# Output kept by token: the square sums by ScalarE's accumulation, the root applied in its copies, four transpositions back and one gate product

## The chip, the cores and the metric

The kernel runs on the 8 cores of one Trainium2 chip, one launch, no communication between the cores. The metric is device microseconds of the slowest core.

## The reference, cut to what matters

Each core takes 2 sequences of 256 tokens (512 tokens, four chunks of 128). Per head (16 of them, 128 channels each) there is a gated delta-rule attention; the change touches how its output `o` is normalized and gated, and the sums of squares of the keys and queries.

```python
q = _l2norm(q) * DK ** (-0.5)
k = _l2norm(k)
...
g2 = (hidden_states @ Wga @ Wgb).reshape(Bn, Tn, H, DV)
normed = o * jax.lax.rsqrt(jnp.mean(o * o, -1, keepdims=True) + EPS) * norm_w
o = normed * jax.nn.sigmoid(g2)
return o.reshape(Bn, Tn, H * DV) @ Wo
```

The kernel never divides `o` by the norm of q: since the output norm divides it out again, it adds |q|² times EPS (and a product of both epsilons) under the root instead. norm_w is multiplied into Wo, and the sigmoid is 0.5·(1 + tanh(g2/2)).

## The kernel before, in words

All data of the tokens stay on chip. The five instruction streams (PE, ACT, DVE, POOL, SP) are written out by hand, in the order in which each engine is to run them, with semaphores between them. `now(engine, unit, names)` waits for a step of the same head, `before(...)` for the same step of the head ahead of it, `older(...)` for the head two ahead. Nothing reorders an engine's stream: an instruction that waits holds all behind it.

A pipeline of 16 steps (`pipeline`) handles five heads at once. In step `a.h`, `step(a, b, c, d, e, p)` runs the six scan levels 1 to 32 (and 64, 128) of head `a`; the triangular inverse (`inv_m`, `inv_t`), the solve and the output product of head `b` = a−1; the projections, convolutions, gates, silu and squares of head `c` = a+1; the output norm and gate of head `d` = a−2; and the split of the weights of head `e` = a+2. The last step and what follows it have no `c`; there the output product `head_out` of the heads fills PE. Step 0 also runs the feed-forward part.

Where the output of head b goes in the kernel before (tile [channel, token], bank `bS`):

- PE `output` (L509 to 517) leaves o in `bS`, at the end of step a.
- ACT `out_sq` (L909) squares all 512 columns into `osq`; DVE `gate_out` (L1190) multiplies `bS` by (1 + tanh) into `OGr`; POOL `out_squares` (L1448) adds `qsq`, the weighted squares of q (made by ACT at L831).
- In the next step (where this head is d), PE `out_norms` (L532) sums over the channels with eight matmuls against a constant; DVE `out_norms` (L1195) copies four columns; POOL `scales` (L1469) raises them to −0.5; PE `spread` (L539) spreads the roots over a bank by four 128-column matmuls of fp32; DVE `scale_out` (L1200) multiplies `OGr` by them into `OG`, which `head_out` reads in the last step.

The key sums are eight matmuls into 64 columns of the array each (`key_norms`, L385), four results per column (SUMS), of which one is read. In the trace an fp32 matmul shows as two passes, each with its own weight load.

Around these places the streams say this. POOL ends a step with `out_squares(b)` and begins the next with `small_cols(c)` (L1417), which copies the head's 16 small constants into `sm`. ACT cannot start `gate_parts(c)` (L783, L784) before that copy; behind it in its stream stand a table load, `tap(c, "k")` (L778, the first convolution tap), the copy M of level 4 (L844), the gate's Exp and Ln, the weight split (L915), `tap(c, "q")` and the copy M of level 8. On DVE the convolutions (L1086) wait for the taps, and `inv_t(b, 4)` (L1169) stands behind two of them. On PE `inv_m(b, h)` (L448) waits for DVE's `t{h/2}_ok`, `inv_t(b, h)` (L464) for ACT's M of that level.

## Time and profile before

| | |
|---|---|
| time, median of 3 runs | 545.65 us (545.2 to 546.42) |
| the profiled execution's own time | 545.28 us |
| its span (slowest core, core 5) | 543.4 us |
| spans of the eight cores | 539.0 to 543.4 us |
| mean granted TensorE clock | 0.981 to 0.991 |
| instructions | 17471 |

The profile page has busy time by engine, the chain of work that ended last, and the costliest groups. Timelines list instructions in order of start, with the idle time ahead of each in brackets and what ended it. Spans are from the first to the last instruction; the time adds what lies around them, 1.9 us in the profiled execution.

### The profile page before, as it was taken

Reading aid. Unit: us, or ns where it says so; the run is one execution under the profiler, and the core shown is the slowest. Engines: PE = TensorE matmul, PEld = TensorE weight load, DVE = VectorE, ACT = ScalarE, POOL = GpSimd, SP = SyncE. Lnnn points to the kernel's source line nnn. Section 1 sums busy time; section 2 is a strip of 40 time slices with the busy share of each in tenths; the row PEclk is TensorE's granted clock in tenths of the full one; section 3 lists DMA queues with packets and bytes.
Section 4 is the critical chain, followed back from the end, with each engine's and each line's share of the span. In section 5 each row is a group of like instructions: output and inputs, shape, how many; then the busy total and the mean of one; then the engine's idle time right before and its main releaser. Section 6 shows DMA issues by size and latency. Waiting matters only on the chain.

```text
span 543.4 us, 17471 instructions; the slowest of 8 cores (539.0 to 543.4 us)
## 1 busy us (share of the span) xinstructions
PE 499.0 (92%) x6738; PEld 393.8 (72%) x6738; DVE 395.9 (73%) x901; ACT 340.0 (63%) x701; POOL 326.4 (60%) x438
## 2 busy tenths in 40 slices
PE   1966687999999999999999999999999999999995
PEld 1555576777777777777777777777777777777774
DVE  5997775978787878787878787878787878643212
ACT  2455474677777777777777777777777776514120
POOL 2157594767676767676767676767676766551101
PEclk9988798999999999999999999999999999999999
DMA  7910001010101010101010101010101000000001
GB/s 233 310 41 2 0 2 35 7 37 7 36 8 36 8 36 6 38 7 35 8 36 7 37 6 37 8 35 8 37 6 36 7 3 8 1 2 6 1 2 40
DMA packets 6417, 16.51 MB, mean 30 GB/s; under 512 B 960, under 2 KB 3136, under 8 KB 5824
## 3 DMA queue, kind: packets, MB, share of 16 engines
q1 hardware_dynamic: 6336, 15.39, 9.0%
q8 instruction: 55, 0.90, 0.7%
q14 instruction: 26, 0.21, 0.1%
HBM read 14.86 MB, written 0.52 MB: 28 GB/s over the span
## 4 chain that ended last, share of the span: by engine, by line
PE 78%; issue 9%; DVE 7%; DMA 3%; POOL 2%; SPq 1%; ACT 0%; POOLq 0%; DVEq 0%; ACTq 0%
PE bank L422 10%; PE bank L448 9%; PE bank L464 8%; PE bank L356 7%; PE bank L358 4%; PE bank L357 4%; PE bank L439 3%; PE bank L526 3%; DMA slots<-wdn_dram 3%; PE bank L685 3%; PE bank L539 3%; PE bank L466 2%; PE bank L514 2%; PE bank L431 2%; PE bank L474 2%
## 5 line engine op out<-in xcount | busy, mean ns | idle before, releaser
L1430 POOL TENSOR_TENSOR G<-G 128x256 f32<-128x256 f32 (+2 forms) x96 | 66.3, 691 | 82.3 <-PE bank L422 58.9
L1086 DVE SCALAR_TENSOR_TENSOR acc<-bank,sm,acc 128x510 f32<-128x510 f32 x144 | 106.4, 739 | 12.3 <-ACT acc L778 11.1
L1122 DVE TENSOR_TENSOR KQ<-KQ,G 128x512 f32<-128x512 f32 (+1 forms) x112 | 77.0, 688 | 32.7 <-PE bank L431 20.6
L1438 POOL TENSOR_TENSOR KL<-KL,G 128x256 f32<-128x256 f32 x96 | 69.7, 726 | 5.0 <-PE bank L431 5.0
L448 PEld LDWEIGHTS bank<-Tm,L 64*64 64x64 f32 x1280 | 43.9, 134 | 33.3 <-issue 31.7
L844 ACT ACTIVATE M<-bank 128x256 f32<-128x256 f32 x80 | 30.3, 379 | 57.5 <-PE bank L448 57.1
L1461 POOL TENSOR_TENSOR mb<-cst,b2n 128x128 f32<-128x128 f32 x96 | 48.8, 527 | 19.5 <-DVE b2n L1109 19.5
L464 PE MATMUL bank<-M,Tt 64*64 64x64 f32 x1152 | 59.6, 224 | 0.2 <-issue 0.2
L422 PE MATMUL bank<-KQ,KL 128*64 128x64 f32 x1280 | 55.3, 229 | 2.8 <-POOL KL L1438 1.7
L1448 POOL TENSOR_TENSOR osq<-osq,qsq 128x512 f32<-128x512 f32 x16 | 20.6, 1285 | 61.6 <-ACT osq L909 61.6
L448 PE MATMUL bank<-Tm,L 64*64 64x64 f32 x1280 | 54.5, 224 | 1.0
L422 PEld LDWEIGHTS bank<-KQ,KL 128*64 128x64 f32 x1280 | 44.3, 138 | 14.4 <-issue 10.3
L464 PEld LDWEIGHTS bank<-M,Tt 64*64 64x64 f32 x1152 | 47.2, 134 | 8.6 <-issue 3.7
L356 PE MATMUL bank<-xh,whi 128*128 128x512 f32 x96 | 48.2, 502 | 1.6 <-DVE acc L1086 1.6
L1169 DVE TENSOR_TENSOR Tm<-bank,Tm 128x128 f32<-128x128 f32 (+1 forms) x80 | 23.0, 287 | 33.1 <-PE bank L464 23.0
L778 ACT ACTIVATE acc<-bank,sm 128x512 f32<-128x512 f32 x48 | 33.0, 687 | 19.3 <-issue 15.4
L357 PE MATMUL bank<-xl,whi 128*128 128x512 f32 x96 | 38.7, 403 | 0.0
L1475 POOL TENSOR_TENSOR wlo<-wraw,whi 128x896 fp32r<-128x896 f32 x16 | 33.8, 2110 | 7.8 <-ACT whi L915 7.8
L358 PE MATMUL bank<-xh,wlo 128*128 128x512 f32 x96 | 38.3, 398 | 0.0
L896 ACT ACTIVATE U<-bank,b 128x128 f32<-128x128 f32 x64 | 20.0, 364 | 25.6 <-PE bank L506 20.5
L685 PE MATMUL bank<-wo,OG 128*128 128x256 f32 x128 | 34.9, 396 | 0.8 <-DVE OG L1200 0.8
L1142 DVE COPY_PREDICATED AQc<-cst,bank 128x128 f32<-128x128 uint32 x96 | 31.9, 332 | 0.0
(154 smaller groups left out, 1196.1 us busy)
## 6 DMA issues: line engine op xcount, KB each, us to landing
wraw<-wh_dram SPq DMA_DIRECT2D x16, 448.0 KB, 3.4
wo<-wo_dram SPq DMA_DIRECT2D x1, 2048.0 KB, 20.4
slots<-wup_dram SPq DMA_DIRECT2D x1, 1024.0 KB, 10.5
slots<-wgt_dram SPq DMA_DIRECT2D x1, 1024.0 KB, 13.3
slots<-wdn_dram SPq DMA_DIRECT2D x1, 1024.0 KB, 15.8
wgb<-wgb_dram SPq DMA_DIRECT2D x16, 64.0 KB, 1.8
xt<-x_dram SPq DMA_DIRECT2D x1, 512.0 KB, 4.6
out_dram<-xt SPq DMA_DIRECT2D x2, 256.0 KB, 2.1
```

Source lines behind the costliest of these rows:

```text
L356: mm(bnk[:, :], whi[p][:, cols], hi, start=first, stop=False)
L357: mm(bnk[:, :], whi[p][:, cols], lo, start=False, stop=False)
L358: return mm(bnk[:, :], wlo[p][:, cols], hi, start=False, stop=last)
L422: last = mm(bnk[rows, c * H:(c + 1) * H].rearrange("p (k n h) -> p k n h", k=2, h=h), left[:, t0:t0 + H], right, start=True, stop=True)
L448: last = mm(bM[rows, c * H:(c + 1) * H], L[p][rows, LEVELS.index(h), c, :], Tm[rows, c, :], start=True, stop=True)
L464: last = mm(bT[rows, c * H:(c + 1) * H], Tt[rows, c, :], M[rows, c, :], start=True, stop=True)
L685: last = mm(out_cols(out_bank, c), OG[:, u.h, c * P:(c + 1) * P], wo[:, u.h, :], start=(u.h == 0 and c % 2 == 0), stop=(u.h == HEADS - 1 a ...
L1086: STT(a, s, sm[:, c0 + 3 - j:c0 + 4 - j], a, ALU.mult, ALU.add).then_inc(S[f"cv{j}_{n}"], 1)
L1122: TT2(o, o, g, ALU.mult).then_inc(S[f"kq{2 * h}"], 1)
L1430: GT(G[2 * h][:, :].unsqueeze(2), g2[:, :, 0, :], g2[:, :, 1, :], ALU.mult)
L1438: GT(o, s, g, ALU.mult).then_inc(S[f"kl{2 * h}"], 1)
L1461: last = GT(mb[:, n, :, :], const(K_SM + SB * n, SB).unsqueeze(1).to_broadcast([P, NC, SB]), b2n[:, :].unsqueeze(2).to_broadcast([P, NC, S ...
```

## The change

The output product now swaps its operands, so that `bS` holds o as [token, channel], a chunk to each 128 columns. ACT takes the squares chunk by chunk, in four activations of 128 columns whose accumulator output is the sum over the channels (`oss`), each already divided by 128. POOL adds `qe` and raises to −0.5 (`scales`), at the end of the step. In the next step ACT multiplies each chunk by its root while copying it to SBUF (`normalize`, four activations), PE turns the four chunks back into `bS` (`out_turn`, behind level 8), and DVE multiplies by (1 + tanh) once, straight into `OG` (`gate_out`). The squares of the queries are no longer added to `osq`: PE sums them as it sums the keys', in `key_norms`, which now makes 16 matmuls into 32 columns each for the keys and 16 for the queries; DVE turns those of the queries into `qe` with one small instruction. Squares of k and q are taken one after the other, behind both silus.

```diff
 def key_norms(u):
     now(pe, u, "ksq_ok", "cv3_q")
-    for c, t0, rows in chunk_halves():
-        last = mm(bY[rows, (NC + c) * H:(NC + c) * H + SUMS], ksq[:, t0:t0 + H], const(K_ONES, SUMS), start=True, stop=True)
+    for n, squares in enumerate((ksq, qsq)):
+        for c, t0, rows in quarters():
+            c0 = (NC + c) * H + n * SUMS
+            last = mm(bY[rows, c0:c0 + SUMS], squares[:, t0:t0 + SB], const(K_ONES, SUMS), start=True, stop=True)
...
-        mm(bS[:, c0 * P:(c0 + 1) * P], U[:, c0, :], AQ[p][:, c0, :], start=True, stop=True)
-        mm(bS[:, c1 * P:(c1 + 1) * P], U[:, c0, :], AXc[p][:, b, P:2 * P], start=True, stop=False)
-        last = mm(bS[:, c1 * P:(c1 + 1) * P], U[:, c1, :], AQ[p][:, c1, :], start=False, stop=True)
+        mm(bS[:, c0 * P:(c0 + 1) * P], AQ[p][:, c0, :], U[:, c0, :], start=True, stop=True)
+        mm(bS[:, c1 * P:(c1 + 1) * P], AXc[p][:, b, P:2 * P], U[:, c0, :], start=True, stop=False)
+        last = mm(bS[:, c1 * P:(c1 + 1) * P], AQ[p][:, c1, :], U[:, c1, :], start=False, stop=True)
...
-def out_norms(u):
-    now(pe, u, "os_ok", "og_raw")
-    for c, t0, rows in chunk_halves():
-        last = mm(bS[rows, c * H:c * H + SUMS], osq[:, t0:t0 + H], const(K_OSC, SUMS), start=True, stop=True)
-    last.then_inc(S["st_mm"], 1)
-def spread(u):
-    now(pe, u, "rr_ok")
+def out_turn(u):
+    now(pe, u, "on_ok")
     for c in range(NC):
-        last = mm(bS[:, c * P:(c + 1) * P], rr[:, c:c + 1].to_broadcast([P, P]), const(K_ID, P),
-                  start=True, stop=True)
-    last.then_inc(S["rb_mm"], 1)
+        last = nc.tensor.transpose(bS[:, c * P:(c + 1) * P], on[:, c, :], const(K_ID, P))
+    last.then_inc(S["oT_mm"], 1)
...
         level(a, h)
-        if d and h == 2:
-            out_norms(d)
         if h > 2:
             dense(fill[h][0])
-        if d and h == 4:
-            spread(d)
+        if d and h == 8:
+            out_turn(d)
...
-def query_squares(u, p):
...
-    A(qsq[p][:, :], kq[:, 1, :], ACT.Square, scale=Q_WEIGHT)
...
 def out_sq(u):
     now(act, u, "o_mm")
-    before(act, u, "st_mm")
-    A(osq[:, :], bS[:, :], ACT.Square).then_inc(S["osq_ok"], 1)
+    before(act, u, "st_ok")
+    for c in range(NC):
+        last = A(osq[:, c, :], bS[:, c * P:(c + 1) * P], ACT.Square, scale=O_SCALE, accum_out=oss[:, c:c + 1])
+    last.then_inc(S["oss_ok"], 1)
+def normalize(u):
+    now(act, u, "rr_ok")
+    before(act, u, "oT_mm")
+    for c in range(NC):
+        last = A(on[:, c, :], bS[:, c * P:(c + 1) * P], ACT.Copy, scale=rr[:, c:c + 1])
+    last.then_inc(S["on_ok"], 1)
...
     gate_ln(c)
+if d:
+    normalize(d)
 if e:
     split(e, p)
...
     silu(c, "k")
-    key_squares(c)
 if b:
     gate2(b)
 if c:
     silu(c, "q")
+    key_squares(c)
...
+TS(qe[:, u.h, :], first_columns(bY[:, NC * H:], SUMS), QK_EPS, Q_EPS, ALU.add, ALU.mult)
...
 def gate_out(u):
-    now(ve, u, "osq_ok", "sg_ok")
-    before(ve, u, "og_ok")
-    STT(OGr[:, :], sg[:, :], 1.0, bS[:, :], ALU.add, ALU.mult).then_inc(S["og_raw"], 1)
+    now(ve, u, "oT_mm", "sg_ok")
+    STT(OG[:, u.h, :], sg[:, :], 1.0, bS[:, :], ALU.add, ALU.mult).then_inc(S["og_ok"], 1)
...
-    TS(st[:, :], first_columns(bS), P * O_EPS * QK_EPS, None, ALU.add).then_inc(S["st_ok"], 1)
...
-    TT2(OG[:, u.h, :], OGr[:, :], bS[:, :], ALU.mult).then_inc(S["og_ok"], 1)
...
     spare(a.h, h)
-    if h == 4 and d:
-        scale_out(d)
+    if h == 8 and d:
+        gate_out(d)
...
-def out_squares(u, p):
-    now(gp, u, "osq_ok")
-    GT(osq[:, :], osq[:, :], qsq[p][:, :], ALU.add).then_inc(S["os_ok"], 1)
...
 def scales(u):
+    now(gp, u, "oss_ok", "b2_ok")
+    GT(st[:, :], oss[:, :], qe[:, u.h, :], ALU.add).then_inc(S["st_ok"], 1)
     now(gp, u, "st_ok")
-    before(gp, u, "rb_mm")
+    before(gp, u, "on_ok")
     GT(rr[:, :], st[:, :], const(K_NHALF, NC), ALU.pow).then_inc(S["rr_ok"], 1)
...
     scaled_masks(a, 1)
-    if d:
-        scales(d)
...
     if b:
-        out_squares(b, 1 - p)
+        scales(b)
```

How the streams change at three places. The first is POOL at the seam of two steps, before and then now (the names: `sm` small constants of head c, G and KL the scan's tiles of head a, `mb` scaled masks):

```order
L1448 TENSOR_TENSOR osq<-osq,qsq 128x512 [waits osq_ok]
L1417 COPY sm<-smalls 128x16 [waits cv3_v,cv3_q,g_ready,cv3_k,const_in]
L1430 TENSOR_TENSOR G<-G 128x128 [waits kq8,kl8,kl2,levels_mm]
L1438 TENSOR_TENSOR KL<-KL,G 128x128x2
L1461 TENSOR_TENSOR mb<-cst,b2n 128x128 [waits ev8,b2_ok]
L1461 TENSOR_TENSOR mb<-cst,b2n 128x128
L1469 TENSOR_TENSOR rr<-st,cst 128x4 [waits rb_mm,st_ok]
```

```order
L1448 TENSOR_TENSOR st<-oss,qe 128x4 [waits b2_ok,oss_ok]
L1451 TENSOR_TENSOR rr<-st,cst 128x4 [waits on_ok,st_ok]
L1402 COPY sm<-smalls 128x16 [waits cv3_v,cv3_q,g_ready,cv3_k,const_in]
L1415 TENSOR_TENSOR G<-G 128x128 [waits kq8,kl8,kl2,levels_mm]
L1423 TENSOR_TENSOR KL<-KL,G 128x128x2
L1441 TENSOR_TENSOR mb<-cst,b2n 128x128 [waits ev8,b2_ok]
L1441 TENSOR_TENSOR mb<-cst,b2n 128x128
```

The power of the output norm stood behind `mb` of the next step and now stands ahead of the copy of `sm`; the add ahead of it has shrunk from 128x512 to 128x4.

The second is ACT from the end of a step to the level-8 copy of M, before and then now (`osq` squares, M copies of the inverse, grel and gbuf the gate, acc taps, whi weight split, `on` the normalized output):

```order
L909 ACTIVATE osq<-bank 128x512 [waits st_mm,o_mm]
L844 ACTIVATE M<-bank 128x256 [waits inverse_m_mm]
L783 ACTIVATE grel<-bank,sm 128x512 [waits proj_g,sm_ok]
L784 ACTIVATE gbuf<-bank,sm 128x512
L767 ACT_TABLE_LOAD
L778 ACTIVATE acc<-bank,sm 128x512 [waits silu_k,proj_k,sm_ok]
L844 ACTIVATE M<-bank 128x256 [waits inverse_m_mm]
L789 ACTIVATE gbuf<-gbuf 128x512 [waits g_read]
L794 ACTIVATE gbuf<-gbuf 128x512 [waits g_exp]
L915 ACTIVATE whi<-wraw 128x896 [waits wh_lo,proj_v,w_in]
L778 ACTIVATE acc<-bank,sm 128x512 [waits silu_q,proj_q,sm_ok]
L844 ACTIVATE M<-bank 128x256 [waits inverse_m_mm]
```

```order
L899 ACTIVATE osq,oss<-bank 128x128 [waits st_ok,o_mm]
L899 ACTIVATE osq,oss<-bank 128x128 x3
L833 ACTIVATE M<-bank 128x256 [waits inverse_m_mm]
L776 ACTIVATE grel<-bank,sm 128x512 [waits proj_g,sm_ok]
L777 ACTIVATE gbuf<-bank,sm 128x512
L760 ACT_TABLE_LOAD
L771 ACTIVATE acc<-bank,sm 128x512 [waits silu_k,proj_k,sm_ok]
L833 ACTIVATE M<-bank 128x256 [waits inverse_m_mm]
L782 ACTIVATE gbuf<-gbuf 128x512 [waits g_read]
L787 ACTIVATE gbuf<-gbuf 128x512 [waits g_exp]
L907 ACTIVATE on<-bank,rr 128x128 [waits oT_mm,rr_ok]
L907 ACTIVATE on<-bank,rr 128x128 x3
```

The squares are four instructions, and four more (`on`) stand between the gate's Ln and the weight split; `whi`, the q tap and the level-8 M follow them as before.

The third is PE at level 8, before and then now (L448/L455 is `inv_m`, L422/L429 `level`, L464/L471 `inv_t`):

```order
L448 MATMUL bank<-Tm,L 64x64 [waits t4_ok,ev8,const_in]
L448 MATMUL bank<-Tm,L 64x64 x7
L422 MATMUL bank<-KQ,KL 64x64 [waits kl8,ev2,kq8,const_in]
L422 MATMUL bank<-KQ,KL 64x64 x7
L464 MATMUL bank<-M,Tt 64x64 [waits s4_ok,inverse_m_ok,const_in]
L464 MATMUL bank<-M,Tt 64x64 x7
```

```order
L455 MATMUL bank<-Tm,L 64x64 [waits t4_ok,ev8,const_in]
L455 MATMUL bank<-Tm,L 64x64 x7
L429 MATMUL bank<-KQ,KL 64x64 [waits kl8,ev2,kq8,const_in]
L429 MATMUL bank<-KQ,KL 64x64 x7
L539 MATMUL bank<-cst,on 128x128 [waits on_ok]
L539 MATMUL bank<-cst,on 128x128 x3
L471 MATMUL bank<-M,Tt 64x64 [waits s4_ok,inverse_m_ok,const_in]
L471 MATMUL bank<-M,Tt 64x64 x7
```

The four transpositions stand between the scan level and `inv_t(b, 8)`, and the sums and the spreading that stood at levels 2 and 4 are gone.

## Rows read from the trace of the kernel before

**Rows 1.** Page of the kernel before: busy time of each engine, and the chain by engine.
```profile
PE 499.0 (92%) x6738; PEld 393.8 (72%) x6738; DVE 395.9 (73%) x901; ACT 340.0 (63%) x701; POOL 326.4 (60%) x438
...
PE 78%; issue 9%; DVE 7%; DMA 3%; POOL 2%; SPq 1%; ACT 0%; POOLq 0%; DVEq 0%; ACTq 0%
```

**Rows 2.** Chain of waits, 270 to 345 us: start us, us, what (a step's pieces).
```profile
283.31 0.56 PE bank L532 x16
...
287.50 0.89 PE bank L539 x8
...
302.51 0.44 PE bank L403 x4
302.95 0.56 PE bank L385 x16
303.51 0.52 PE bank L392 x16
```

**Rows 3.** Timeline of ACT, 296 to 336 us: start us, us, engine, line, tiles [idle before].
```profile
303.54 1.15 ACT L838 ACTIVATE Vn<-bank,nh 128x128 f32<-128x128 f32 x4
...
308.29 0.60 ACT L909 ACTIVATE osq<-bank 128x512 f32<-128x512 f32 x1 [0.51 <-PE bank L516]
...
310.43 0.69 ACT L783 ACTIVATE grel<-bank,sm 128x512 f32<-128x512 f32 x1 [1.13 <-POOL sm L1417]
...
313.00 0.69 ACT L778 ACTIVATE acc<-bank,sm 128x512 f32<-128x512 f32 x1
...
315.06 0.93 ACT L915 ACTIVATE whi<-wraw 128x896 fp32r<-128x896 f32 x1
317.07 0.69 ACT L778 ACTIVATE acc<-bank,sm 128x512 f32<-128x512 f32 x1 [1.08 <-issue]
317.66 0.38 ACT L844 ACTIVATE M<-bank 128x256 f32<-128x256 f32 x1
...
326.60 0.38 ACT L856 ACTIVATE M<-bank 64x256 f32<-64x256 f32 x1 [0.57 <-PE bank L474]
```

**Rows 4.** Timeline of POOL, same stretch.
```profile
308.96 1.29 POOL L1448 TENSOR_TENSOR osq<-osq,qsq 128x512 f32<-128x512 f32 x1 [2.06 <-ACT osq L909]
310.19 0.20 POOL L1417 COPY sm<-smalls 128x16 f32<-128x16 f32 x1
...
312.74 1.02 POOL L1469 TENSOR_TENSOR rr<-st,cst 128x4 f32<-128x4 f32 x1
```

**Rows 5.** Timeline of DVE, same stretch.
```profile
313.73 0.75 DVE L1086 SCALAR_TENSOR_TENSOR acc<-bank,sm,acc 128x510 f32<-128x510 f32 x1 [0.83 <-ACT acc L778]
...
316.14 0.29 DVE L1169 TENSOR_TENSOR Tm<-bank,Tm 128x128 f32<-128x128 f32 x1 [0.23 <-PE bank L464]
...
319.05 0.28 DVE L1169 TENSOR_TENSOR Tm<-bank,Tm 128x128 f32<-128x128 f32 x1
...
321.00 0.69 DVE L1122 TENSOR_TENSOR KQ<-KQ,G 128x512 f32<-128x512 f32 x1 [0.17 <-PE bank L422]
```

**Rows 6.** Timeline of PE, 300 to 328 us.
```profile
315.41 0.68 PE L464 MATMUL bank<-M,Tt 64*64 64x64 f32 x16
...
316.92 0.68 PE L448 MATMUL bank<-Tm,L 64*64 64x64 f32 x16
...
318.14 0.68 PE L464 MATMUL bank<-M,Tt 64*64 64x64 f32 x16
...
322.70 0.68 PE L448 MATMUL bank<-Tm,L 64*64 64x64 f32 x16
```

**Rows 7.** Groups by line and shape: small instructions, busy us, mean ns.
```profile
L1535 POOL TENSOR_SCALAR rstd<-mv 128x4 f32<-128x4 f32 x1 | 0.2, 243 | 7.6 <-DMA smalls<-small_dram 7.6
L1058 ACT ACTIVATE smalls<-smalls 128x16 f32<-128x16 f32 x1 | 0.2, 231 | 6.0 <-DMA smalls<-small_dram 6.0
```

**Rows 8.** Timeline of all engines, 527 to 544 us: the last head's end.
```profile
532.31 0.60 ACT L909 ACTIVATE osq<-bank 128x512 f32<-128x512 f32 x1 [1.69 <-PE bank L516]
...
538.24 1.99 PE L685 MATMUL bank<-wo,OG 128*128 128x256 f32 x8 [0.78 <-DVE OG L1200]
```

More of the change, by code:

```diff
@@ L46 @@
 K_SM = K_ID64 + H
-K_OSC = K_SM + NLEV * SB
-K_HALF = K_OSC + H
+K_MASKS_END = K_SM + NLEV * SB
+K_HALF = K_MASKS_END
 K_NHALF = K_HALF + NC
@@ L68 @@
 O_EPS = 1e-6
-Q_WEIGHT = P * O_EPS ** 0.5
+Q_EPS = P * O_EPS
+O_SCALE = P ** -0.5
 def constants():
@@ L167, in build @@
         mb = sb("mb", [P, NLEV, NC, SB])
-        qsq = [sb(f"qsq{p}", [P, TOK]) for p in range(2)]
+        qsq = sb("qsq", [P, TOK])
+        qe = sb("qe", [P, HEADS, NC])
         b2 = sb("b2", [P, HEADS, NC])
@@ L185, in build @@
         sg = sb("sg", [P, TOK])
-        OGr = sb("OGr", [P, TOK])
-        osq = sb("osq", [P, TOK])
+        on = sb("on", [P, NC, P])
+        osq = sb("osq", [P, NC, P])
+        oss = sb("oss", [P, NC])
         st = sb("st", [P, NC])
@@ L212, in build @@
                       "kq16", "kq32", "kq64", "kq128", "ev0", "ev1", "ev2", "ev4", "ev8", "ev16", "ev32",
-                      "k64_ok", "t1_ok", "t2_ok", "t4_ok", "t8_ok", "t16_ok", "t32_ok", "s1_ok", "s2_ok", "s4_ok", "s8_ok", "s16_ok", "s32_ok", "r_ok", "og_raw", "st_ok",
-                      "og_ok"],
-            "POOL": ["wh_lo", "sm_ok", "g_sum", "os_ok", "kl2", "kl4", "kl8", "kl16", "kl32", "kl64", "kl128", "nh_ok",
-                     "mb0", "mb1", "mb2", "wo_ok", "rr_ok"],
[3 rows of a table added]
         }
@@ L296, in chunk_halves, with quarters @@
             return [(c, c * P + s * H, slice(s * H, (s + 1) * H)) for c in range(NC) for s in range(2)]
+        def quarters():
+            return [(c, c * P + q * SB, slice(q * SB, (q + 1) * SB)) for c in range(NC) for q in range(P // SB)]
         def level64_part(f, k):
@@ L824, in key_squares @@
                 before(act, u, "ssk_mm")
-                A(ksq[:, :], kq[:, 0, :], ACT.Square).then_inc(S["ksq_ok"], 1)
-            def query_squares(u, p):
+                A(ksq[:, :], kq[:, 0, :], ACT.Square)
                 now(act, u, "silu_q")
-                older(act, u, "st_mm")
-                A(qsq[p][:, :], kq[:, 1, :], ACT.Square, scale=Q_WEIGHT)
+                A(qsq[:, :], kq[:, 1, :], ACT.Square).then_inc(S["ksq_ok"], 1)
             def v_norm(u, p):
@@ L901, in gate2 @@
                 now(act, u, "gg_mm")
-                before(act, u, "og_raw")
+                before(act, u, "og_ok")
                 A(sg[:, :], bG[:, :], ACT.Tanh, scale=0.5).then_inc(S["sg_ok"], 1)
@@ L1044, in first_head @@
                 silu(first, "k")
-                key_squares(first)
                 tap(first, "v")
                 silu(first, "q")
+                key_squares(first)
                 split(Unit(1), 1)
@@ L1063, in _ @@
             b, d = pipeline(step)
-            gate2(b)
             for h in LEVELS[1:]:
                 inv_m(b, h)
+                if h == 2:
+                    normalize(d)
+            gate2(b)
             inv_m64(b)
@@ L1072, in _ @@
             out_sq(b)
+            normalize(b)
         @block.vector
@@ L1093, in first, with first_columns @@
                     .then_inc(S["kq1"], 1)
[L1095 to L1097 removed]
+            def first_columns(bnk, n=0):
+                return bnk[:, 0:NC * H].rearrange("p (c s) -> p c s", c=NC)[:, :, n]
             def norms(u):
@@ L1186, in gate_out @@
             def gate_out(u):
-                now(ve, u, "osq_ok", "sg_ok")
-                before(ve, u, "og_ok")
-                STT(OGr[:, :], sg[:, :], 1.0, bS[:, :], ALU.add, ALU.mult).then_inc(S["og_raw"], 1)
-            def out_norms(u):
-                now(ve, u, "st_mm")
-                before(ve, u, "rr_ok")
-                TS(st[:, :], first_columns(bS), P * O_EPS * QK_EPS, None, ALU.add).then_inc(S["st_ok"], 1)
-            def scale_out(u):
-                now(ve, u, "rb_mm", "og_raw")
-                TT2(OG[:, u.h, :], OGr[:, :], bS[:, :], ALU.mult).then_inc(S["og_ok"], 1)
+                now(ve, u, "oT_mm", "sg_ok")
+                STT(OG[:, u.h, :], sg[:, :], 1.0, bS[:, :], ALU.add, ALU.mult).then_inc(S["og_ok"], 1)
             def step(a, b, c, d, e, p):
@@ L1215, in step @@
                     up(a, h)
-                    if h == 2 and d:
-                        out_norms(d)
                     if c:
```

28 lines of the change are left out of this document (6 added, 22 removed), and 5 rows, old and new, of the table PER_HEAD.

## The prediction

> **What bounds the kernel now.** I read the page first [rows 1]: PE is busy 92% of the span, no other engine over 73%, and the chain that ended last lies on PE for 78% of it. That says that PE's work counts at full price, but not that taking work off PE shortens the run: the other engines reach PE by a loop in every step, and the timelines of one steady step (a new head every step) tell how much room that loop has. Then the chain of waits [rows 2], for the price of a group of matmuls, its change-over from the group ahead included. Then ACT, POOL, DVE and PE in the same step [rows 3 to 6]; the reader is to see in the brackets who is waited for. ACT's gate (grel) waited 1.13 us for POOL's copy of `sm`, which stood behind POOL's add into `osq`, which had waited 2.06 us for ACT's squares [rows 3, 4]. So from the end of the output product a loop runs over squares, POOL, `sm`, gate, table load, k tap, to DVE's convolutions and ACT's copies M, and from there back to PE. DVE's `inv_t(b, 4)` waited only 0.23 us [rows 5]; its result was there at 316.14 + 0.29 = 316.43, PE used it at 316.92 [rows 6]: 0.49 us of room. ACT's level-8 M ended at 317.66 + 0.38 = 318.04 [rows 3], PE used it at 318.14: 0.10 us of room.
>
> **PE's own bill, a steady step.** Removed: the channel sums, 0.56, and the spreading, 0.89 [rows 2]. Added: four transpositions. The four of `v_turn` (L403), same shape, took 0.44 [rows 2]; they stand between two 64-column groups, so a second change-over comes on top, about 0.18: 0.62. The key sums were 16 passes in 0.56 and become 64 passes (two sums, 16 quarters, two passes) into 32 columns. No row has 32 columns. Bounds: by column work, 16 passes of 64 columns took 0.56 and 8 of 128 took 0.89 [rows 2], 35 and 111 ns a pass, with two 64-column tiles side by side; halving the columns and putting four tiles side by side quarters the pass, to 8 or 9 ns, and 64 of them cost what 16 did; by count, 64 × 35 ns = 2.24. I take 0.71, +0.15, since the drop from 111 to 35 ns is more than the columns alone give, so that tiles do run side by side. PE's bill: −0.56 − 0.89 + 0.62 + 0.15 = −0.68 us a step.
>
> **The loop.** ACT's squares: one activation of 0.60 [rows 3] becomes four of 128 columns with accumulator. Lower bound 0.60, the same columns in one piece. The nearest row is the four 128-column activations out of a bank, `Vn`, 1.15 in all. If each accumulator is also read by an instruction of its own, as long as the smallest activation, 0.231 [rows 7], it is 1.15 + 0.92 = 2.07. I take 1.15, +0.55. POOL: add and copy stood 310.19 − 308.96 = 1.23 apart; now a 4-column add (0.24, as the 4-column row [rows 7]) and the power (1.02 [rows 4]), with their own wait some 1.37, +0.14. So `sm`, and with it the gate, the k tap and level 4's M, come 0.69 later: tap at 313.69, and M, which follows a tap by 0.59 and takes 0.38 [rows 3], ends at 314.66, while PE, 0.56 and 0.89 lighter, would ask for it at 315.41 − 1.45 = 313.96 [rows 6]. It waits, and has then still gained 0.7 us.
>
> DVE takes the gain: its first convolution goes from 313.73 to 314.42, and `inv_t(b, 4)`, which could have gone 0.23 before 316.14, goes at 316.60; its result is there at 316.89, so PE's level-8 `inv_m` starts at 316.93, where it started before (316.92). **All that PE saved up to here is a wait.** From there PE goes on with `inv_m`, the scan level and the new transpositions: `inv_t(b, 8)` at 318.14 + 0.62 + 0.01 = 318.77. ACT is no better: behind the gate's Ln stand `normalize(d)`, some 1.01 (`Vn`'s 1.15, less the overlap of the last), and 0.69 of lateness, which eat the 1.08 us in which it waited for PE ahead of the q tap: tap at about 317.6, M at 318.2 to 318.57. That is just under 318.77; both chains say +0.6.
>
> DVE once more: `inv_t(b, 8)` goes at 319.47 (319.05 before, so +0.42), then the one gate product, at 128x512 about 0.6 with overlap (0.69 alone [rows 5]), now behind this point where the old OG product stood ahead of it; less the 0.17 wait [rows 5] that is +0.85 at 321.00, and `inv_t(b, 16)` behind it frees level 32's `inv_m` [rows 6] about 0.8 late. From level 32 to the end of the step PE's work stands in one row, so the lateness stays, and the sums add 0.15: **+0.95 us a step**. The squares of q, one activation of about 0.60, move ahead of M64, where ACT waited 0.57 [rows 3]: 0.03, which I leave out. qe is one more small DVE instruction where DVE has room; the DMA queues are not touched.
>
> **The sum.** The seam with a head c behind it and an output ahead of it occurs in steps 2 to 14: 13 × 0.95 = +12.4. The three other key sums: +0.5. The last step and the stretch behind it have no gate, PE is filled with output products there, and the loop has room: each keeps PE's −0.56 − 0.89 + 0.62 = −0.83, together −1.7. The end of the last head [rows 8], from squares at 532.31 to output product at 538.24, is 5.93 now; new: 1.15 + 1.37 + 1.15 (normalize) + 0.64 (four transpositions and their drain) + 0.69 (gate product) and five hand-overs of 0.05: 5.25, −0.7. In all 12.4 + 0.5 − 1.7 − 0.7 = +10.5 on the profiled execution's own 545.28 us (span 543.4 and 1.9 around it): 555.8. That execution is 0.4 us under the median of the runs, 545.65, so **556 us**.
>
> **Forecast's own range.** With squares at the lower bound the seam costs +0.14 instead of +0.69, a step some +0.4, the whole 545.3 + 5.2 − 1.9 = 548.6. With 1.6 us for the squares (a read of half a small activation each) a step is +1.4: 561.6. Chance 0.60.
>
> **Rivals.**
> 1. The accumulator is read by a full instruction per chunk and nothing overlaps: squares 2.07, 0.92 more a step, 555.8 + 12 = 567.8. For it: four separate results to write out. Against: `Vn`'s four follow each other every 0.25 us. Chance 0.12. The Trainium skill ("VectorE: DVE Perf Modes", Two Vector instructions with no wait between them) counts an operation that writes out its accumulator as two instructions, on VectorE; no row here shows one on either engine.
> 2. The 32-column passes cost what 64-column ones do: 2.24 − 0.71 = 1.53 more in each of 13 steps and half of that in three more, 555.8 + 22 = 578. It decides as soon as a pass costs over 20 ns, where PE's own bill turns positive. For it: 16 passes with 4 moving columns cost no less than 16 with 64 do (0.56 for L385, 0.52 for the diagonal's L392 [rows 2]), so the moving side is not what is paid. Against: that same fact says that the weight load is, and it halves. Chance 0.12. The Trainium skill ("TensorE: Matmul & The Clock Gate", Wait — 56ns, not 53.3ns?) speaks against the change here: by it starts of matmuls never come closer than about 25 ns, and with that the 64 passes would be an estimated 1.6 us. The 35 ns of the rows neither meets nor breaks it.
> 3. The other side, faster: the loop has more room than I read, and PE's bill comes through: 13 × −0.68 + 0.5 − 2.4 = −10.7, 534.6. It needs the copy of `sm` no later than now, so squares and POOL's two instructions together within 1.83 us, and DVE's convolutions to start before the old 313.73; M of level 8 has 0.10 us of room. For it: the page's chain, all PE. Against: the brackets of ACT and POOL. Chance 0.10.
> 4. The seam is no later than now but no earlier: a step costs only the sums or a little less, and the end gives 2.4 back, 543 to 547. Chance 0.06.
>
> **The numbers.** Likeliest 556. The range leaves out rival 3 and rival 2: 543 to 569. A measurement of this kernel tells about 0.2%, 1.1 us, from no change. Faster: 0.10 + 0.02 of rival 4 = 0.12; within 0.2%: 0.04 + 0.02 = 0.06; slower: 0.82.
>
> **What will show it.** In a steady step: ACT's four squares about 1.15 us, `sm` copied 0.7 us later behind the output product than now; PE's `inv_t(b, 4)` starting with a wait for ACT's M, `inv_m(b, 8)` with one for DVE; in the chain, DVE and ACT pieces where now is only PE; PE less than 90% busy; the group of 64 sum passes 0.6 to 0.8 us. If that group takes over 1.5 us, rival 2 holds; if the squares take 2 us, rival 1. If PE shows no new wait at levels 4 to 8 and the step is shorter than before, the loop was read wrongly.

## The result

| | before | after |
|---|---|---|
| time, median | 545.42 us (544.88 to 546.42, 4 runs) | 560.3 us (559.65 to 561.11, 4 runs) |
| ratio | | 1.0271, 95% interval 1.025 to 1.0292 |
| span of the slowest core (core 5 in both) | 543.4 us | 557.9 us |
| spans of the eight cores | 539.0 to 543.4 us | 551.6 to 557.9 us |
| one steady step | 27.07 us | 28.13 us |

The change costs 2.7%: 14.4 us between the two profiled executions, where the prediction's sum had 10.5. Most of these kernels have executions in which two to six cores show a lower granted clock (0.88 to 0.96 in the mean) than the others; below, step lengths are read from the other cores, and a time is given only for executions without such cores.

### The profile page after: what moved, and what is told of

It is laid out like the page before. It is cut to its first block and busy times, and to the rows that moved or that the text cites. A ratio compares the mean times of both kernels' runs of the same rounds, so it can differ in the third digit from the quotient of the medians.

```text
span 557.9 us, 18497 instructions; the slowest of 8 cores (551.6 to 557.9 us)
## 1 busy us (share of the span) xinstructions
PE 493.0 (88%) x7186; PEld 381.0 (68%) x7186; DVE 385.0 (69%) x885; ACT 361.0 (65%) x877; POOL 304.6 (55%) x438
## 5 line engine op out<-in xcount | busy, mean ns | idle before, releaser
L1089 DVE SCALAR_TENSOR_TENSOR acc<-bank,sm,acc 128x510 f32<-128x510 f32 x144 | 106.5, 739 | 29.8 <-ACT acc L771 28.5
L455 PEld LDWEIGHTS bank<-Tm,L 64*64 64x64 f32 x1280 | 44.3, 134 | 42.6 <-issue 41.1
L1423 POOL TENSOR_TENSOR KL<-KL,G 128x256 f32<-128x256 f32 x96 | 68.3, 711 | 5.0 <-PE bank L438 5.0
L471 PE MATMUL bank<-M,Tt 64*64 64x64 f32 x1152 | 60.0, 224 | 10.3 <-issue 10.2
L471 PEld LDWEIGHTS bank<-M,Tt 64*64 64x64 f32 x1152 | 47.8, 134 | 25.0 <-issue 22.0
L455 PE MATMUL bank<-Tm,L 64*64 64x64 f32 x1280 | 54.5, 224 | 9.8 <-DVE Tm L1173 9.8
L429 PE MATMUL bank<-KQ,KL 128*64 128x64 f32 x1280 | 55.3, 229 | 2.8 <-POOL KL L1423 1.7
L1441 POOL TENSOR_TENSOR mb<-cst,b2n 128x128 f32<-128x128 f32 x96 | 42.6, 463 | 24.3 <-DVE b2n L1113 24.3
L429 PEld LDWEIGHTS bank<-KQ,KL 128*64 128x64 f32 x1280 | 44.6, 138 | 14.6 <-issue 10.2
L1448 POOL TENSOR_TENSOR st<-oss,qe 128x4 f32<-128x4 f32 x16 | 3.2, 201 | 70.9 <-ACT osq L899 70.9
L682 PE MATMUL bank<-wo,OG 128*128 128x256 f32 x128 | 36.2, 410 | 0.8 <-DVE OG L1193 0.8
```

Of the source, the lines that this page charges most:

```text
L429: last = mm(bnk[rows, c * H:(c + 1) * H].rearrange("p (k n h) -> p k n h", k=2, h=h), left[:, t0:t0 + H], right, start=True, stop=True)
L455: last = mm(bM[rows, c * H:(c + 1) * H], L[p][rows, LEVELS.index(h), c, :], Tm[rows, c, :], start=True, stop=True)
L471: last = mm(bT[rows, c * H:(c + 1) * H], Tt[rows, c, :], M[rows, c, :], start=True, stop=True)
L682: last = mm(out_cols(out_bank, c), OG[:, u.h, c * P:(c + 1) * P], wo[:, u.h, :], start=(u.h == 0 and c % 2 == 0), stop=(u.h == HEADS - 1 a ...
L1089: STT(a, s, sm[:, c0 + 3 - j:c0 + 4 - j], a, ALU.mult, ALU.add).then_inc(S[f"cv{j}_{n}"], 1)
L1423: GT(o, s, g, ALU.mult).then_inc(S[f"kl{2 * h}"], 1)
```

## The profile after

The page, where it answers to [rows 1]: busy time of each engine; then the queue that brings PE's instructions; then three costly groups with the idle time ahead of them.

```profile
PE 493.0 (88%) x7186; PEld 381.0 (68%) x7186; DVE 385.0 (69%) x885; ACT 361.0 (65%) x877; POOL 304.6 (55%) x438
...
q8 instruction: 58, 0.95, 0.7%
...
L1089 DVE SCALAR_TENSOR_TENSOR acc<-bank,sm,acc 128x510 f32<-128x510 f32 x144 | 106.5, 739 | 29.8 <-ACT acc L771 28.5
...
L471 PE MATMUL bank<-M,Tt 64*64 64x64 f32 x1152 | 60.0, 224 | 10.3 <-issue 10.2
...
L455 PE MATMUL bank<-Tm,L 64*64 64x64 f32 x1280 | 54.5, 224 | 9.8 <-DVE Tm L1173 9.8
```

PE has 6 us less work than before and the span is 14 us longer: its busy share falls from 92 to 88%. Two waits of PE are new. L455 (`inv_m`) waits 9.8 us in all for DVE, L471 (`inv_t`) 10.2 us, booked as "issue". The convolutions of DVE wait 28.5 us for ACT's taps, 11.1 before.

Timeline of ACT on core 5 in a steady step: start us, us, engine, line, tiles, idle time ahead in brackets. It answers to [rows 3].

```profile
317.19 0.28 ACT L899 ACTIVATE osq<-bank 128x128 f32<-128x128 f32 x1 [0.50 <-PE bank L523]
317.36 0.19 ACT L899 ACTIVATION_READ_ACCUMULATOR osq<-bank 128x1 f32 x1
317.46 0.27 ACT L899 ACTIVATE osq<-bank 128x128 f32<-128x128 f32 x1
...
318.11 0.22 ACT L899 ACTIVATION_READ_ACCUMULATOR osq<-bank 128x1 f32 x1
...
320.10 0.69 ACT L776 ACTIVATE grel<-bank,sm 128x512 f32<-128x512 f32 x1 [1.50 <-POOL sm L1402]
...
322.68 0.69 ACT L771 ACTIVATE acc<-bank,sm 128x512 f32<-128x512 f32 x1
323.27 0.38 ACT L833 ACTIVATE M<-bank 128x256 f32<-128x256 f32 x1
...
327.14 0.41 ACT L833 ACTIVATE M<-bank 128x256 f32<-128x256 f32 x1
```

Same step, POOL (to [rows 4]):

```profile
318.41 0.20 POOL L1448 TENSOR_TENSOR st<-oss,qe 128x4 f32<-128x4 f32 x1 [2.54 <-ACT osq L899]
318.69 1.02 POOL L1451 TENSOR_TENSOR rr<-st,cst 128x4 f32<-128x4 f32 x1
319.67 0.40 POOL L1402 COPY sm<-smalls 128x16 f32<-128x16 f32 x1
```

DVE (to [rows 5]):

```profile
319.32 0.69 DVE L1126 TENSOR_TENSOR KQ<-KQ,G 128x512 f32<-128x512 f32 x1 [1.31 <-PE bank L429]
...
323.40 0.75 DVE L1089 SCALAR_TENSOR_TENSOR acc<-bank,sm,acc 128x510 f32<-128x510 f32 x1 [2.17 <-ACT acc L771]
```

PE (to [rows 6]):

```profile
323.74 0.68 PE L471 MATMUL bank<-M,Tt 64*64 64x64 f32 x16 [0.79 <-issue]
...
325.75 0.68 PE L455 MATMUL bank<-Tm,L 64*64 64x64 f32 x16 [0.44 <-DVE Tm L1173]
...
326.98 0.66 PE L539 MATMUL bank<-cst,on 128*128 128x128 f32 x4
...
327.65 0.68 PE L471 MATMUL bank<-M,Tt 64*64 64x64 f32 x16
...
332.44 0.68 PE L455 MATMUL bank<-Tm,L 64*64 64x64 f32 x16 [0.32 <-DVE Tm L1173]
```

This is the loop of the prediction, and it can be followed from row to row. Each of the four squares is followed by an instruction of its own that reads the accumulator, 0.19 to 0.22 us, which begins before the square has ended: a pair follows the one ahead by 0.25 to 0.27, the four pairs end at 318.33, 1.14 us after the start. POOL adds, takes the root, and copies `sm` at 319.67. The gate waits 1.50 us for that copy, the tap and M stand behind the gate, DVE behind the tap, and PE waits for M (0.79 at level 4; M ends at 323.65, PE goes on at 323.74) and then for DVE (0.44 at level 8). Counted from the start of the squares, the gate starts 2.91 us later, before 2.14; level 8's `inv_m` 8.56, before 8.63; the new transpositions stand behind that, and level 8's `inv_t` follows at 10.46, before 9.85; level 32's `inv_m` at 15.25, before 14.41. That is +0.61 and +0.84, as forecast; the whole step is 1.05 longer.

One row differs from what it was. The copy of `sm` took 0.20 us [rows 4] and takes 0.40 here: it now lies beside DVE's product of two SBUF tiles, KQ times G (319.32 to 320.01). So it is on all eight cores: all 104 of these copies that lie beside that product take 0.4 us, and the 16 of the same size clear of it 0.2. Experiment 7 returns to this.

**The second cost** is not in the loop. Chain of waits of core 0, 420 to 425 us:

```profile
420.31 0.65 PE bank L392 x57
420.95 0.27 PE bank L399 x4
421.22 2.12 issue
423.34 0.91 PE bank L399 x12
424.24 1.15 PE bank L505 x4
```

The 64 short passes (L392; the chain counts 57 of them) take 0.65 us. Four passes into the next group PE stops for 2.12 us with nothing to wait for, and then runs at half clock; the row that stands at 1.15 takes 0.64 in other steps. Windows of core 0 around it (us, busy time of PE, PEld, DVE, ACT, POOL, then the granted clock):

```profile
420.30:421.20 0.90, 0.90 (x69) 0.76 (x68) 0.87 (x2) 0.90 (x4) 0.90 (x1) 1.00 0.58 225
423.30:425.40 2.10, 2.06 (x18) 1.72 (x20) 0.00 (x0) 0.00 (x0) 0.00 (x0) 0.51 0.04 8
```

The clock is 1.00 (2.4 GHz) ahead of the stop and 0.51 (1.2 GHz) behind it. That step is 33.24 us long on core 0, 32.62 on core 4, 30.21 and 29.92 on cores 3 and 7, all in the same step of the program; core 5 has a stop in another one, 29.17. In the kernel before, no steady step on any core is more than 0.05 us off the median.

**The third** is at the end. Timelines of PE behind the last head's output product, core 1 and core 5 (to [rows 8]):

```profile
544.97 0.66 PE L539 MATMUL bank<-cst,on 128*128 128x128 f32 x4 [2.05 <-ACT on L907]
...
546.40 1.99 PE L682 MATMUL bank<-wo,OG 128*128 128x256 f32 x8 [0.78 <-DVE OG L1193]
```

```profile
549.72 0.66 PE L539 MATMUL bank<-cst,on 128*128 128x128 f32 x4 [2.04 <-ACT on L907]
...
551.15 3.53 PE L682 MATMUL bank<-wo,OG 128*128 128x256 f32 x8 [0.78 <-DVE OG L1193]
```

The same eight matmuls take 1.99 us on core 1 and 3.53 on core 5, where the granted clock in that window is 0.56. Before, PE stood idle for 1.16, 0.30 and 0.78 us here, with matmuls in between, and no core slowed down.

Core 5 is the slowest core of both profiles, so its stretches give the ledger (sums of spans between the first squares of successive heads):

| stretch of core 5 | before | after | difference |
|---|---|---|---|
| to the first head's squares | 118.64 | 119.03 | +0.39 |
| 12 steady steps | 325.0 | 339.2 | +14.2: 12 x 1.05 = 12.6, stops and shorter excesses 1.6 |
| step 14 | 27.03 | 28.76 | +1.7: about 0.9, stops 0.8 |
| last step | 32.99 | 32.08 | -0.9 |
| stretch behind it | 28.64 | 26.95 | -1.7 |
| from the last squares to the end | 11.13 | 11.88 | +0.75: -0.76, half clock 1.5 |
| span | 543.4 | 557.9 | +14.5 |

## The experiments

Theory A: the seam, in which `sm` waits for squares and root, sets the steady step. Theory B: something else does, the short passes or ACT's four copies. Beside these: the stops come from the short passes.

### 1. `sm` ahead of the root

```diff
                 up(a, 2)
-                if c:
+                if c and a.h == 0:
                     small_cols(c)
...
+                if e:
+                    small_cols(e)
                 if b:
                     scales(b)
```

> The changed kernel with one POOL step moved: the 16 constants of the next head are copied ahead of the add and power of the output norm instead of behind them. Loop theory (the late copy of sm holds the gate, and through k tap and M the levels 4 to 8): the gate starts 1.5 us earlier in each steady step, PE's waits ahead of L471 at level 4 (0.79) and L455 at level 8 (0.44) go, a step takes about 26.8 us instead of 28.1, time 541 to 546 us. Rival, that PE's own work or its instruction supply is what grew: the copy is off the path, 558 to 561 us.

Steady step 26.80 us, time 543.02 us in one execution. The copy now stands ahead of the squares, and takes 0.20 again. Timeline of POOL, ACT and PE at the seam, core 5:

```profile
329.73 0.20 POOL L1402 COPY sm<-smalls 128x16 f32<-128x16 f32 x1 [1.06 <-DVE acc L1089]
...
329.98 0.28 ACT L899 ACTIVATE osq<-bank 128x128 f32<-128x128 f32 x1 [0.51 <-PE bank L523]
...
331.26 0.71 ACT L776 ACTIVATE grel<-bank,sm 128x512 f32<-128x512 f32 x1
...
337.37 0.68 PE L455 MATMUL bank<-Tm,L 64*64 64x64 f32 x16 [0.16 <-DVE Tm L1173]
```

The gate follows 1.28 us behind the start of the squares, in place of 2.91, without a wait. One instruction at another place takes back 1.33 us a step, more than the change had cost. Theory A holds; what the move adds beyond the undoing, 27.07 - 26.80 = 0.27, is part of PE's saving, which is there once nothing holds it.

### 2. The root late as well

As 1, and POOL's add and root go behind the next step's first scaled masks.

```diff
                 scaled_masks(a, 1)
+                if d:
+                    scales(d)
...
-                if b:
-                    scales(b)
+                if e:
+                    small_cols(e)
```

> The changed kernel with the add and the power of the output norm where the old power stood (POOL, next step, behind the scaled masks of levels 4 and 8), and the constants copied at the seam. Loop theory: as the run before or up to 2 us less, since the scan's level 4 on POOL also starts 1.3 us earlier, 540 to 546 us. If normalize then waits for the root, more than the run before. Rival theory of PE's work: 558 to 561.

Steady step 26.58 us, another 0.22 less; spans 532.4 to 539.0 us on the four cores whose clock was not low. There is no time to compare with the forecast's 540 to 546: every one of the six executions had cores at a low clock, the lowest was 548.33 us. Of the 0.68 us of PE's bill 0.49 has come through. The stops are still there: on these four cores a step is up to 2.3 us longer.

### 3. The same move in the kernel before

```diff
+                if e:
+                    small_cols(e)
                 if b:
                     out_squares(b, 1 - p)
```

> The kernel before the change with the same POOL step moved (constants ahead of the add of the squares). Loop theory: before the change PE was not waiting at levels 2 to 8, so an earlier gate frees nothing: 544 to 546 us, within 0.2% of before. Rival, that the seam was already setting the step there: 2 us or more faster.

Steady step 27.07 as without it, ratio 1.001 (0.9997 to 1.0023). In the kernel before the seam lay under PE's own work: the wait of the gate there cost nothing. The loop binds only once PE has less to do and the seam more.

### 4. Sums in 64-column tiles

```diff
-                    for c, t0, rows in quarters():
+                    for c, t0, rows in chunk_halves():
                         c0 = (NC + c) * H + n * SUMS
-                        last = mm(bY[rows, c0:c0 + SUMS], squares[:, t0:t0 + SB], ...
+                        last = mm(bY[rows, c0:c0 + SUMS], squares[:, t0:t0 + H], ...
```

> The changed kernel with the sums of squares in 64 columns (32 passes a head instead of 64). The trace of the change showed 64 passes in 0.65 us, and irregular stops of PE of 0.3 to 2.4 us inside the group behind them, with no wait in the code. By the price of the passes alone a step grows by about 0.3 us: 563 to 565 us. If the stops come from the run of very short passes (instructions not there in time), they go, and the slowest core gives back 2 to 5 us: 557 to 561 us.

Steady step 28.42, +0.28, and no stop over 0.3 us on the six cores whose clock was not low; 560.15 us, ratio 1.0291 (1.0267 to 1.0314). The short passes save 0.28 us a step, 12 x 0.28 = 3.4 us, and the kernel with them is no faster (560.3): the stops and what follows them give it back.

### 5. One copy without the root

```diff
-                for c in range(NC):
-                    last = A(on[:, c, :], bS[:, c * P:(c + 1) * P], ACT.Copy, scale=rr[:, c:c + 1])
+                last = A(on[:, :, :], bS[:, :].rearrange("p (c n) -> p c n", c=NC), ACT.Copy)
```

> The four copies that bring the output's root in as their scale become one 128x512 copy without it (left out: the root of the output norm, so the output is not normalized). ACT gets back about 0.5 us in the stretch between the gate's Ln and the q tap of each step. If DVE's chain alone (gate, tap, convolutions, inv_t(b, 4), inv_m(b, 8)) sets the step, it stays at 28.1 us, 558 to 561 in all. If ACT's chain to level 8's M carries part of the lateness, the step falls by up to 0.3 (27.8), 554 to 557. If ACT's whole added work is what counts, it falls by 0.5, 551 to 554.

This leaves out the root, so the output is not normalized. Steady step 27.99, 556.38 us, in one execution. Half a microsecond less on ACT shortens the step by 0.14. ACT's copy M of level 8 ends 0.51 us earlier, and PE's `inv_t(b, 8)` starts only 0.07 earlier: DVE's chain, through `inv_m(b, 8)`, holds it there. So in the changed kernel ACT's chain ended last, by about 0.1 us, and DVE's alone would give 27.99. Step and time fall into the forecast's second case: 12 x 0.14 and 0.55 us in the end stretch, where nothing covers the copies, are 2.2 us.

### 6. All three together

`sm` at the seam, the root late (as 2), the sums in 64-column tiles (as 4).

> Copy of sm at the seam, POOL's add and power behind the next step's first scaled masks (as in e2_scales_late), and the sums as 32 passes of 64 columns in place of 64 of 32. By the step lengths measured so far: 26.58 + 0.28 = 26.86 us a step, the kernel 538 to 543. If the stops of PE come from the number of very short passes, none over 0.3 us is left; if they come from anything else, stops of 0.5 us and more remain in some steps.

Steady step 26.87 on all eight cores, the largest excess of one step 0.19 us, time 539.85 to 540.64 us in three executions, **ratio 0.9909 (0.9891 to 0.9927) to the kernel before**. Chain of waits of core 6, around the group in which the changed kernel stopped:

```profile
409.23 1.03 PE bank L392 x32
410.26 0.52 PE bank L399 x16
410.78 0.64 PE bank L505 x4
```

32 passes of 64 columns in 1.03 us are 32 ns each; the 64 of 32 columns took 0.65. The program was run once more beside experiment 11, on another chip:

> The same program as e6_late_halves, beside e11_four_behind on its chip: 539.5 to 541 us, 0.7 to 1.1% under the kernel before, some core with 3.8 us for the last 8 matmuls.

539.66 us (538.74 to 540.64), ratio 0.9908 (0.989 to 0.9925). The last eight matmuls took 3.78 us on one core (core 7) in the profiled execution of the first run, and 1.99 us on all cores in that of the second, where the forecast had some core at 3.8.

### 7. One more square at the seam

```diff
                 before(act, u, "st_ok")
+                A(osx[:, :], bS[:, :], ACT.Square)
                 for c in range(NC):
```

> The changed kernel with one more activation ahead of the four squares, a 128x512 square of the same bank into a buffer of its own that nobody reads: the squares, and everything behind them in the loop, start about 0.5 us later, the buffer adds no wait. If the loop through the seam sets the step, it grows by that amount, from 28.13 to 28.6 to 28.75, and the time by 6 to 8 us. If something else sets the step (PE's own work, or the copies ahead of the transpositions), it grows by less than 0.2 and the time by less than 3 us.

Between the two cases: step 28.42, +0.28, time 563.43 in one execution. The squares do start 0.49 us later, yet the step took only 0.28 of it. The timelines of POOL and DVE (core 5) tell why:

```profile
317.12 0.20 POOL L1404 COPY sm<-smalls 128x16 f32<-128x16 f32 x1
```

```profile
316.30 0.69 DVE L1128 TENSOR_TENSOR KQ<-KQ,G 128x512 f32<-128x512 f32 x1 [1.31 <-PE bank L430]
```

Here the copy starts 0.13 us after DVE's product has ended, and takes 0.20. In the changed kernel it lay beside that product and took 0.40. So the gate is later by 0.49 - 0.20 = 0.29 us, and the step is longer by 0.28: from the copy of `sm` on the loop passes lateness to the step one to one. In this kernel 120 copies, all but the first on each of the eight cores, take 0.2. It also closes the term of the prediction: the gate is 0.77 later than before (0.58 for squares and root, 0.20 for the slower copy), forecast 0.69, and the step 1.05, forecast 0.95. The Trainium skill ("GPSIMD Engine Reference", Specifications) says that GpSimd's way to SBUF is shared with VectorE and that VectorE instructions with two SBUF inputs contend for it; by that rule, the rows agree, 0.40 beside such a product and 0.20 clear of it.

### 8. Key sums ahead of the diagonal, query sums behind it

As 2, with 32-column tiles.

```diff
-                    key_norms(c)
+                    key_norms(c, 0)
                     diagonal(c)
+                    key_norms(c, 1)
```

> As e2_scales_late with 32-column tiles, but the 32 passes of the key sums ahead of the diagonal and the 32 of the query sums behind it. Step 26.6 to 26.8. If it is the unbroken run of 64 very short passes that PE's supply of instructions does not keep up with, the stops go or become shorter than 0.3 us; if it is their number in a stretch of a few us, they stay as they were with e2_scales_late (0.2 to 2.8 us in some steps).

Steady step 26.67. One and the same step is 1.2 to 2.8 us longer on seven of eight cores; 540.72, 542.48 and 543.37 us, ratio 0.9943 (0.9917 to 0.9969). Two groups of 32 with 16 longer passes between them are no better than one of 64. Chain of waits, core 2:

```profile
407.05 0.36 PE bank L392 x32
407.41 0.62 PE bank L400 x16
408.02 0.29 PE bank L392 x20
408.31 1.22 issue
409.53 0.29 PE bank L392 x12
```

The stop comes after the 20th pass of the second group, and on core 0 after the 20th as well: at the same instruction of the program. That points to the stream of instructions. It comes in packets of 16 KB on queue 8, 58 of them in this program and 55 before. In each of these stops a packet had landed a nearly fixed time ahead of PE's first instruction after it:

| kernel, core | packet landed | PE goes on | between |
|---|---|---|---|
| after, 0 | 421.96 | 423.34 | 1.38 |
| after, 3 | 423.19 | 424.66 | 1.47 |
| after, 4 | 421.41 | 422.85 | 1.44 |
| after, 7 | 423.21 | 424.67 | 1.46 |
| after, 5 | 171.57 | 173.06 | 1.49 |
| e8, 0 | 406.80 | 408.06 | 1.26 |
| e8, 2 | 408.13 | 409.53 | 1.40 |
| e10, 2 | 424.13 | 425.59 | 1.46 |

On core 7 of this kernel, the one without a stop, the packet of that stretch landed at 403.66, 3 us ahead of the second group. So PE ran out of instructions, and those that it needed had come late. The Trainium skill ("Runtime: NRT & Kernel Launch", Instruction fetch mechanics) says that an engine's instructions are refilled in blocks of 16 KiB, 256 of them, and that the cost of crossing a block is mostly hidden. The trace agrees with the block: PE's 14,979 instructions (matmuls, weight loads, waits for semaphores) make 58.5 of them for 58 packets, the 14,099 of the kernel before 55.1 for 55. The cost is hidden in the kernel before and not in this one.

Counted in the same way, the stops tell where the blocks end. The seven traces with 64 sum passes to a head (the changed kernel and experiments 1, 2, 5, 7, 8 and 10) have 66 waits of PE of over 0.2 us that do not recur in every step. All of them stand ahead of one of four instructions of PE, the 3771st, 9915th, 11,707th or 13,499th, which are 24, 7 and 7 times 256 apart, and behind the landing of a packet by 1.24 to 1.62 us. In the other seven traces, with 14,099 or 13,955 instructions, there is none over 0.2. In these four places the end of a block falls 123 to 202 instructions behind the start of the key sums, where the group is going by or has just gone by; in the other steps it falls at most 109 or at least 216 behind it, and there is no such wait. So it is always the same few steps. Why the packet comes late there is open: weights of 448 KB are loaded in the same stretch of each step, but the kernel before loads them too.

The edit of experiments 4 and 6 therefore did two things: it halved the passes of a group and moved the ends of the blocks. The place alone does not make the stop: with 32 passes six steps still have the end of a block 116 to 202 instructions behind the start of the group, and none of them a stop.

### 9. One filler behind the root

As 6, and one of two output products that stood together goes behind a wait for POOL's add.

```diff
             outputs(INVERSE_OUTPUTS, "o")
+            now(pe, b, "st_ok")
+            outputs(INVERSE_OUTPUTS, "st")
             out_turn(b)
```

> As e6_late_halves, and in the stretch behind the last step one of the two output products that stood together ahead of the transpositions goes behind a wait for POOL's add, so that PE is not idle for 3.5 us there. If that idle time is what brought the half clock in the last projection (8 matmuls in 3.53 us in place of 1.99 on some cores), those 8 take about 2.0 us on all cores, and the time is 0.5 to 1.5 us below e6_late_halves. If the clock falls for other reasons, it is the same within 0.5 us.

540.34 and 541.47 us, no gain. Three of eight cores still ran the last matmuls at the low clock (2.99 to 3.78 us). The idle time was only cut in two, 0.64 and 1.13 us. What the idle time does is tested in 11.

### 10. Each 64-column sum twice

As 6, 64 passes of 64 columns.

```diff
-                    for c, t0, rows in chunk_halves():
+                    for c, t0, rows in chunk_halves() * 2:
```

> e6_late_halves with each of the 32 sum passes of 64 columns done twice, the second over the first (same result): as many passes in the group as with 32-column tiles, 64, but longer ones. If it is the number of passes in a group that PE's supply of instructions fails at, stops of 0.5 us and more come back in some steps. If it is how fast they go by (64 passes in 0.65 us with 32 columns), there are none over 0.3 us here. The step in either case 26.87 plus the second 32 passes, 27.8 to 28.0 us.

Steady step 27.80, in one execution. At the 11,707th instruction PE stops again, on two cores: 0.81 us on core 2, whose step is 2.2 us longer, and 0.26 on core 7. Chain of waits, core 2:

```profile
422.65 1.97 PE bank L392 x64
424.62 0.17 PE bank L399 x4
424.78 0.81 issue
425.59 0.57 PE bank L399 x12
```

The 64 passes took 1.97 us here, three times as long as the short ones, and PE stops at the same place behind them. The number of instructions and the ends of the blocks are those of the changed kernel, the passes alone are longer. So the number brings the stop back even where the passes go by slowly; how fast they go by sets its length, and how many cores have one. There were four of 1.57 to 2.12 us at this place in the changed kernel, with a group 1.32 us shorter.

Most of what this kernel loses besides is not a stop. On cores 0, 2, 3, 4 and 5 one step is 1.3 to 2.1 us longer without one: behind such a group the granted clock falls to half though PE is busy all the while (core 3: 1.00 from 143 to 146 us, 0.50 from 147 to 149, PE busy in all of both). So a wait of PE is not the only thing behind which the clock falls; what brings it down there is open.

### 11. Four fillers behind the last output product

As 6, and two more output products go behind the last head's output product.

```diff
-                 "m64": 1, "u0": 1, "x": 1, "u1": 1, "o": 2}
+                 "m64": 1, "u1": 1, "o": 4}
```

> e6_late_halves with two more of the output products of the last stretch moved behind the last output product: four there, so that PE is at work for nearly all of the 3.3 us in which ACT squares, POOL takes the root and ACT copies. If the idle time of PE there is what brings the half clock in the last projection, its 8 matmuls take 1.99 us on all cores. The stretch ahead of the squares gets shorter by up to 1.8 us where the moved products covered nothing, by 0 where they covered a wait of their own length; the kernel 538.5 to 540.5.

The last matmuls take 1.99 us on all eight cores, as they did without this edit in the other run on this chip, so that says nothing by itself. What is new is a half clock ahead of them. Timeline of PE, core 0, the stretch from which the fillers were taken:

```profile
521.65 0.79 PE L505 MATMUL bank<-U,AX 128*128 128x128 f32 x4 [0.72 <-ACT U L885]
522.95 1.22 PE L513 MATMUL bank<-R,Tx 128*128 128x128 f32 x4 [0.51 <-DVE R L1187]
523.97 1.91 PE L682 MATMUL bank<-wo,OG 128*128 128x256 f32 x4
...
532.21 0.66 PE L539 MATMUL bank<-cst,on 128*128 128x128 f32 x4
533.65 1.99 PE L682 MATMUL bank<-wo,OG 128*128 128x256 f32 x8 [0.78 <-DVE OG L1193]
```

Windows of the same core:

```profile
522.90:528.20 5.30, 5.25 (x20) 4.89 (x21) 0.00 (x0) 0.62 (x2) 0.00 (x0) 0.50 0.00 0
532.20:536.00 3.80, 2.66 (x13) 1.85 (x12) 1.70 (x3) 0.00 (x0) 0.00 (x0) 1.00 0.00 0
```

The waits of 0.72 and 0.51 us are new; the one of 0.47 ahead of L498 stands in experiment 6 too, but there an output product follows each of these groups, and now none comes between them. Behind the three waits the granted clock is 0.50 for 5 us; on seven of eight cores the stretch ahead of the squares is 28.1 to 29.5 us, in place of 26.95 on all cores of both runs of experiment 6's program. Times 541.38 and 541.85, against 538.74 to 540.64 of experiment 6's program on the same chip. With idle time of PE put into a stretch the low clock came there, though not on every core. That the idle time of 2.04 us is what brings it at the end is likely from this, not shown: with the same 2.04 us it came on four cores of the changed kernel, one of experiment 6 and none of its second run.

## Why the prediction was right, and where it was not

The forecast was 556.0 us, 543 to 569; it came out at 560.3. The direction and its mechanism hold.

- **Loop, seam.** Forecast: squares 1.15, root and add 1.37 with their waits, `sm` 0.69 later. Measured 1.14, 1.34 from the end of the squares to the copy of `sm`, and the gate 0.77 later. The squares are right; what was missing was the copy of `sm` itself, 0.20 to 0.40, priced as unchanged although the move put it beside DVE's product. Part of the nearness is luck: POOL's add and root were priced at 0.14 more than before and came to 0.04 (1.34 from the end of the squares to the copy, 1.30 before), so that the squares, add and root made 0.58 of the 0.69, and the copy's 0.20 came on top.
- **Loop, behind the seam.** Forecast: `inv_m(b, 8)` starts where it did, `inv_t(b, 8)` +0.63, level 32 +0.8; step +0.95. Measured -0.07, +0.61, +0.84; step +1.05. The term was undersized by 0.10 x 13 = 1.3 us: the copy's 0.20, less the 0.10 too much for POOL's pair. Experiments 1 and 7 show the loop as the cause, from either side.
- **Both chains say +0.6.** Nearly: the two end within about 0.1 us of each other, ACT's last (5); without ACT's lateness the step would be 27.99.
- **PE's bill, -0.68.** The sums were forecast at 0.71 and took 0.65, the transpositions 0.66 for 0.62. With the loop out of the way 0.49 of it appears in the step (2), the rest does not; PE keeps waits of 0.2 to 0.3 us for DVE there. How much of them could go was not tried.
- **The ends.** Forecast: the last step and the stretch behind it -0.83 each, the end -0.7. Measured -0.92, -1.70, and 5.17 for 5.93 from squares to product, -0.76. The stretch behind the last step was mis-sized: up to level 2's `inv_t` PE takes 1.20 us less, since the channel sums had come there with a wait of 0.56 us for POOL that the forecast left out, and at level 4 the transpositions with what follows take 0.51 less than the spreading.
- **Rival 1**, accumulator read at full price. Half of its premise is true: the read is an instruction, and takes 0.21 us, near the 0.231 of [rows 7]. It overlaps the next square, so the price is 0.25 a pair and not 0.52, no more than `Vn`'s activations without a read (four in 1.15). The Trainium skill's count ("VectorE: DVE Perf Modes", Two Vector instructions with no wait between them), two instructions for one with an accumulator, agrees with the rows, on ScalarE.
- **Rival 2**, short passes at the price of longer ones: refuted, by 0.65 us for 64. The start floor of about 25 ns that the Trainium skill states ("TensorE: Matmul & The Clock Gate", Wait — 56ns, not 53.3ns?) gave an estimated 1.6; measured are 10 ns a pass with four column tiles side by side, so that by this row the floor does not hold across tiles.
- **Rival 3**, faster: its condition, `sm` no later than now, was made true by experiment 1, and the kernel came out at 543, not 534.6.
- **The step that failed** is the one that is not there: "the DMA queues are not touched", and PE's passes priced by their duration alone. With 48 more passes and as many weight loads in the group, PE outran its instructions in some steps (up to 5.1 us in one of core 0, stop and half clock together), and the fillers' new places left PE idle for 2.04 us in one piece at the end, after which some cores ran at the low clock. On core 5 these are 1.6 + 0.8 + 1.5 = 3.9 us, which with the 1.3 of the loop less the 1.0 of the ends make 4.2; the sum and the result are 3.9 apart. That the time came out well inside the range owes something to the ends' 1.0, which had the other sign.

## What to carry to other kernels

Before work is taken off the busiest engine, ask which instruction of another engine stands in a queue behind the piece that grows, and whether it needs to: here a 0.2 us copy with no input from the new work stood behind squares and root, and one line's place decided between +2.7% and, with the other two edits, -0.9%. An instruction stream has a price beside its durations: count the matmuls that a group adds, not only their columns, and see where in the stream they fall. And when a filler is moved, see how long PE is then idle in one piece, and where.
